# Attention of the last transformer block: keys on partitions, four heads per quad on row groups, maxima from a first pass, normalisation behind the value product

### What does this kernel compute?

```python
q, k, v = jnp.split(layer_norm(x, ln1_w) @ c_attn_w.T, 3, axis=-1)   # 12 heads of 16
scores = jnp.einsum('bhqd,bhkd->bhqk', q, k) * (1.0 / math.sqrt(D))
scores = jnp.where(causal, scores, -jnp.inf)
att = jax.nn.softmax(scores, axis=-1)
y = jnp.einsum('bhqk,bhkd->bhqd', att, v)
x = x + y.transpose(0, 2, 1, 3).reshape(B, T, C) @ c_proj_w.T
x_ln = layer_norm(x, ln2_w)      # then a mixture of 8 experts, top 2, capacity 190
```

### Which lines change?

Work is now image by image, without a loop. A bank set of four ("quad", aligned to banks 0 to 3 or 4 to 7, `ring.align`) holds one m of three, with the four heads g of row groups 0, 32, 64 and 96 in one bank each.

- Pass one (`row_scores`): the scores as before with queries on partitions, but with the four heads of a quad next to each other in the program: four masks of 284 columns, four products of 95 columns, four of 189. DVE reduces a whole quad by two instructions (380 and 756 columns) into `nmx`. Nothing else is done with these scores.
- `maxima`: PE multiplies `nmx` by minus the identity (`nid`), which lays the negated maxima along the queries on partition 32g+16, and DVE adds them to the q tile (`subtract_maxima`). The k tile has ones on that partition, from a bias row of `wq2`.
- Pass two (`column_scores`): keys on partitions, with 17 rows per head, so that the maxima are subtracted in the product: four masks of 250 columns, four products of 189 columns with 128 keys, four of 61 with the other 61 keys. ACT exponentiates a quad by one instruction of 1000 columns and writes `PT`, which the value product reads as it is. The 36 transposes of an image, their copies, the read-out of sums and the multiplications on POOL are gone.
- The value matrix has a column of ones, so the value product (`weighted`) also gives the sums. `y_rows` transposes the result back to tokens on partitions (six transposes per image), DVE divides (`normalise`), `y_columns` transposes again (four), and `projected` projects with two parts of 96 rows rather than three of 112.
- v32 has a buffer for each of the four images; DVE clears all four and `nmx`, sets the ones and makes `nid` before PE may begin (`v_set`). The copy to `xb` is gone. 14 products with the identity (`spin`) stand ahead of the transposes of ln3. bn_stats of layernorm 7 moves into the residual add.

```diff
-                    for g in range(4):
-                        r = slice(32 * g, 32 * g + AD)
-                        pA, pB = take(("SA", s, g), i), take(("SB", s, g), i)
-                        te.matmul(pA[0:QT, 0:474], identb[0:QT, 0:QT], maskA[:, :], start=True, stop=False, skip_group_check=True)
-                        te.matmul(pB[0:QT, 0:378], identb[0:QT, 0:QT], maskB[:, :], start=True, stop=False, skip_group_check=True)
-                        for m in range(3):
-                            te.matmul(pA[0:QT, m * QT:(m + 1) * QT], qk[s][r, m, 0:QT], qk[s][r, 3 + m, 0:QT], start=False, stop=True, skip_group_check=True)
...
+            def row_scores(i):
+                q = qk[i % 2]
+                te.wait_ge(*ring.done(("q2", i, 2)))
+                for m in range(3):
+                    ps = quad("S", i, m)
+                    for g in range(4):
+                        te.matmul(ps[g][0:QT, 0:QT + N], identb[0:QT, 0:QT], maskS[:, :], **scale1)
+                    for g in range(4):
+                        r = slice(32 * g, 32 * g + AD)
+                        te.matmul(ps[g][0:QT, 0:QT], q[r, m, 0:QT], q[r, 3 + m, 0:QT], **more)
+                    for g in range(4):
+                        r = slice(32 * g, 32 * g + AD)
+                        mm = te.matmul(ps[g][0:QT, QT:QT + N], q[r, m, N - QT:N], q[r, 3 + m, :], **more)
+                    mm.then_inc(bank_full, 4)
+
+            def maxima(i):
+                te.wait_ge(*ring.done(("S", i, 2, 3)))
+                for z, ms in enumerate(((0, 1), (2,))):
+                    ps = take(("mT", i, z))
+                    for q, m in enumerate(ms):
+                        te.matmul(ps[:, q * N:q * N + QT], nmx[i % 2][:, 0, m, :], nid, start=True, stop=True)
+                        mm = te.matmul(ps[:, q * N + N - QT:(q + 1) * N], nmx[i % 2][:, 1, m, :], nid, start=True, stop=True)
+                    mm.then_inc(bank_full, 1)
+
+            def column_scores(i):
+                q = qk[i % 2]
+                te.wait_ge(*ring.done(("mT", i, 1)))
+                for m in range(3):
+                    ps = quad("T", i, m)
+                    for g in range(4):
+                        te.matmul(ps[g][:, 0:KT], identb[:, :], maskT[:, :], **scale1)
+                    for g in range(4):
+                        r = slice(32 * g, 32 * g + AD + 1)
+                        te.matmul(ps[g][:, 0:N], q[r, 3 + m, 0:128], q[r, m, :], **more)
+                    for g in range(4):
+                        r = slice(32 * g, 32 * g + AD + 1)
+                        mm = te.matmul(ps[g][0:K1, N:KT], q[r, 3 + m, 128:N], q[r, m, 128:N], **more)
+                    mm.then_inc(bank_full, 4)
...
+            te.wait_ge(v_set, 1)
+            qkv_part(0)
+            row_scores(0)
+            qkv_part(1)
             te.wait_ge(*loaded("moe"))
+            for i in range(B):
+                maxima(i)
+                if i >= 1:
+                    y_rows(i - 1)
+                if i + 1 < B:
+                    row_scores(i + 1)
+                column_scores(i)
+                if i + 2 < B:
+                    qkv_part(i + 2)
+                if i >= 1:
+                    y_columns(i - 1)
+                weighted(i)
+                if i >= 1:
+                    projected(i - 1)
+            y_rows(B - 1)
+            y_columns(B - 1)
+            projected(B - 1)
...
+            for i in range(B):
+                st(ve.memset(v32[i], 0.0))
             for s in range(2):
-                st(ve.memset(v32[s], 0.0))
-            own()
...
+            def row_maxima(i):
+                for m in range(3):
+                    full(("S", i, m, 3))
+                    src = quad(("S", i, m, 0))
+                    ve.tensor_reduce(nmx[i % 2][:, 0, m, AD:128:32], src[0:QT, :, 0:QT], X, ALU.max)
+                    ve.tensor_reduce(nmx[i % 2][:, 1, m, AD:128:32], src[0:QT, :, QT:QT + N], X, ALU.max).then_inc(emptied_v, 4)
```

More of the change, by code:

```diff
@@ L32 @@
 QT = 95
+K1 = N - 128
+KT = N + K1
 BANKS = 8
@@ new lines, in y_rows, with y_columns @@
+            def y_rows(i):
+                te.wait_ge(*ring.done(("ya", i, 1)))
+                for z in range(2):
+                    ps = take(("yt", i, z))
+                    for m in range(3):
+                        mm = te.transpose(ps[0:QT, m * 128:(m + 1) * 128], yr[:, m, z * (N - QT):z * (N - QT) + QT], ident[:, :])
+                    mm.then_inc(bank_full, 1)
+            def y_columns(i):
+                te.wait_ge(*ring.done(("yt", i, 1)))
+                ps = take(("yb", i))
+                for z in range(2):
+                    for k in range(2):
+                        c0 = k * N + z * (N - QT)
+                        mm = te.transpose(ps[0:DH, c0:c0 + QT], yq[:, z, k * DH:(k + 1) * DH], ident[0:QT, 0:QT])
+                mm.then_inc(bank_full, 1)
@@ new lines, in qk_out, with weights_out @@
+            def qk_out(i):
+                for z, ms in enumerate(((0, 1), (3, 4), (2, 5))):
+                    ps = full(("q2", i, z))
+                    dst = qk[i % 2][0:113, ms[0]:ms[1] + 1:ms[1] - ms[0], :]
+                    ac.activation(dst, ps[0:113, 0:2 * N].rearrange("p (q n) -> p q n", q=2), ACT.Copy).then_inc(emptied_s, 1)
+            def weights_out(i):
+                for m in range(3):
+                    full(("T", i, m, 3))
+                    ac.activation(PT[:, m, :, :], quad(("T", i, m, 0))[:, :, 0:KT], ACT.Exp, scale=float(AD) ** -0.5).then_inc(emptied_s, 4)
@@ L1025, in _ @@
+            qk_out(1)
+            for i in range(B):
+                weights_out(i)
+                if i + 2 < B:
+                    qk_out(i + 2)
+                if i >= 1:
+                    yb_out(i - 1)
+                y_out(i)
+            yb_out(B - 1)
             ac.wait_ge(var_ready, 7)
@@ L1052, in full, with quad, layernorm @@
                 return psum[ring.bank(key)]
+            def quad(key):
+                c0 = ring.bank(key) * BANK
+                return banks[:, c0:c0 + 4 * BANK].rearrange("p (g n) -> p g n", g=4)
             def bc(ap, shape):
                 return ap.unsqueeze(len(ap.shape)).to_broadcast(shape)
-            def layernorm(var_n, src=h, dst=xn):
-                for t in range(NT):
-                    st(ve.bn_stats(bn[:, t, :], src[:, t, :]))
-                own()
+            def layernorm(var_n, src=h, dst=xn, stats=True):
+                if stats:
+                    for t in range(NT):
+                        st(ve.bn_stats(bn[:, t, :], src[:, t, :]))
+                    own()
                 for t in range(NT):
@@ L1518, in _, with v_out @@
-            residual("cp", h2)
-            layernorm(7, h2, xn)
+            for i in range(B):
+                st(ve.memset(v32[i][:, :, :, AD], 1.0))
+            ve.tensor_scalar(nid, ident[0:QT, 0:QT], -1.0, None, ALU.mult).then_inc(v_set, 1)
+            own()
+            def v_out(i):
+                ps = full(("v2", i))
+                ve.tensor_copy(v32[i][:, 0, :, 0:AD], ps[:, 0:D].rearrange("p (h d) -> p h d", h=AH))
+                ve.tensor_copy(v32[i][0:K1, 1, :, 0:AD], ps[0:K1, D:2 * D].rearrange("p (h d) -> p h d", h=AH)).then_inc(emptied_v, 1)
@@ new lines, in normalise @@
+            def normalise(i):
+                for z in range(2):
+                    ps = full(("yt", i, z))
+                    heads = ps[0:QT, 0:384].rearrange("p (m g n) -> p m g n", m=3, g=4)
+                    st(ve.reciprocal(rcs[:, z, :, :], heads[:, :, :, AD]))
+                    own()
+                    ve.tensor_tensor(yq[:, z, :].rearrange("p (m g d) -> p m g d", m=3, g=4), heads[:, :, :, 0:AD],
+                                     rcs[:, z, :, :].unsqueeze(3).to_broadcast([QT, 3, 4, AD]), ALU.mult).then_inc(emptied_v, 1)
@@ new lines, in add_projected @@
+            def add_projected(i):
+                ps = full(("cp", i))
+                for q, t in enumerate(CP[i]):
+                    it = ve.tensor_tensor(h2[:, t, :], ps[0:TT, q * D:(q + 1) * D], h2[:, t, :], ALU.add)
+                it.then_inc(emptied_v, 1)
+                ve.wait_ge(*ring.done(("cp", i)))
+                for t in CP[i]:
+                    st(ve.bn_stats(bn[:, t, :], h2[:, t, :]))
+            v_out(0)
+            row_maxima(0)
+            v_out(1)
+            for i in range(B):
+                subtract_maxima(i)
+                if i >= 1:
+                    normalise(i - 1)
+                if i + 1 < B:
+                    row_maxima(i + 1)
+                if i + 2 < B:
+                    v_out(i + 2)
+                if i >= 1:
+                    add_projected(i - 1)
```

268 lines of the change are left out of this document (122 added, 146 removed).

### Where does the old version spend its time?

One profiled execution on the slowest core, in us unless ns is written; L12 is line 12 of the kernel. 1 busy time (PEld: TensorE's weight loads), 2 busy tenths in 40 slices (PEclk: granted clock), 3 DMA queues, 4 the chain that ended last, 5 costly groups with the idle time before them and its releaser, 6 DMA issues.

```text
span 638.7 us, 9285 instructions
## 1 busy us (share of the span) xinstructions
PE 564.8 (88%) x3321; PEld 503.3 (79%) x3321; DVE 261.5 (41%) x758; ACT 212.3 (33%) x529; POOL 106.2 (17%) x104
## 2 busy tenths in 40 slices
PE   6999899999899999999999785999999964599990
PEld 5768889576889999999997685868977854499990
DVE  1731924165673333333335975334344445122112
ACT  3041523223714444444423423355356220011220
POOL 0020000020002222121210000016005330672221
PEclk9886958668996999999999796855875675599996
DMA  8950000000000122222231100000000040164424
GB/s 271 258 122 1 2 1 0 1 1 1 1 1 19 62 89 92 92 92 92 92 111 37 38 1 0 1 2 0 1 0 0 1 142 5 32 182 136 151 60 116
DMA packets 19772, 36.82 MB, mean 58 GB/s; under 512 B 6581, under 2 KB 13828, under 8 KB 18718
## 3 DMA queue, kind: packets, MB, share of 16 engines
q1 hardware_dynamic: 17182, 34.49, 17.7%
q0 software_dynamic: 2560, 1.93, 1.2%
HBM read 32.75 MB, written 4.07 MB: 58 GB/s over the span
## 4 chain that ended last, share of the span: by engine, by line
PE 55%; issue 25%; DVE 10%; POOL 5%; DMA 2%; ACT 2%; SPq 0%; POOLq 0%; ACTq 0%; DVEq 0%
PE bank L426 34%; PE bank L767 4%; POOL wB L1621 4%; PE bank L756 3%; PE bank L753 3%; PE bank L512 1%; PE bank L754 1%; PE bank L750 1%; PE bank L779 1%; PE bank L444 1%; DMA big<-yd 1%; DVE lg L1377 1%; ACT xT L989 1%; DVE big L1367 1%; PE bank L554 1%
## 5 line engine op out<-in xcount | busy, mean ns | idle before, releaser
L426 PE MATMUL bank<-raw,big 128*126 128x192 f32 (+1 forms) x480 | 79.9, 326 | 0.0
L426 PEld LDWEIGHTS bank<-raw,big 128*126 128x126 f32 (+1 forms) x480 | 78.2, 178 | 0.0
L426 PE MATMUL bank<-xS,wA 128*128 128x378 f32 x288 | 66.6, 339 | 0.5 <-POOL wB L1621 0.5
L1351 DVE TENSOR_TENSOR big<-bank,big 128x378 f32<-128x378 f32 x48 | 26.5, 552 | 66.8 <-PE bank L426 47.6
L1621 POOL TENSOR_TENSOR wB<-raw,wA 128x768 fp32r<-128x768 f32 x16 | 28.7, 1815 | 148.6 <-ACT wA L950 148.6
L426 PEld LDWEIGHTS bank<-xS,wA 128*128 128x128 f32 x288 | 51.1, 189 | 1.4 <-issue 1.4
L426 PE MATMUL bank<-xS,wB 128*128 128x378 f32 x192 | 48.8, 335 | 0.0
L956 ACT ACTIVATE big<-bank 128x378 f32<-128x378 f32 x48 | 23.2, 487 | 63.1 <-PE bank L426 63.1
L431 PE MATMUL bank<-ident 128*128 128x128 f32 x266 | 37.2, 307 | 4.7 <-ACT lg L973 4.0
L431 PEld LDWEIGHTS bank<-ident 128*128 128x128 f32 x266 | 36.5, 223 | 5.6 <-ACT lg L973 4.5
L426 PE MATMUL bank<-big,raw 96*128 96x190 f32 x192 | 34.5, 342 | 2.4 <-issue 2.4
(11 more groups left out here) (374 smaller groups left out, 1063.9 us busy)
## 6 DMA issues: line engine op xcount, KB each, us to landing
raw<-in_fgu SPq DMA_DIRECT2D x8, 1152.0 KB, 5.1
raw<-in_mfc SPq DMA_DIRECT2D x8, 576.0 KB
raw<-in_mpj SPq DMA_DIRECT2D x8, 576.0 KB, 4.6
big<-in_w SPq DMA_DIRECT2D x5, 576.0 KB, 7.0
raw<-in_fdn SPq DMA_DIRECT2D x8, 288.0 KB, 5.2
big<-in_p SPq DMA_DIRECT2D x3, 432.0 KB, 4.8
yd<-big SPq DMA_DIRECT2D x1, 1134.0 KB
xd<-xn SPq DMA_DIRECT2D x2, 567.0 KB
```

The costliest lines, as they stand in the source:

```text
L426: mm = te.matmul(o, l, r, start=first and k == 0, stop=last and k == len(pairs) - 1)
L1351: ve.tensor_tensor(aT[s][:, m, u * HALF:(u + 1) * HALF], ps[:, 0:HALF], sg[:, 3 * u + m, :], ALU.mult).then_inc(emptied_v, 1)
```

### How long did it take before?

| | |
|---|---|
| median of 3 runs | 634.9 us |
| profiled execution, its own time | 640.52 us |
| its span | 638.7 us |
| mean granted clock of TensorE | 0.82 |
| busy: PE, DVE, ACT, POOL | 88%, 41%, 33%, 17% of the span |
| the stage, first projection to last residual add | 394.3 to 515.2 us |

### Faster or slower?

Change in run time: -4.1%.

The changed kernel takes 612.1 us, the median of 4 runs (607.3 to 617.9), where the kernel before took 635.1 on the same chip: ratio 0.959, 95% interval 0.954 to 0.965. Its profiled execution took 611.0 us (span 609.2), against 640.5 (638.7) before. The forecast was 598, with a range of 588 to 625: right in sign, and 14 us too low in size. Medians and ranges here are over all runs of a kernel, while ratios leave out runs that lie over 1.5% above its fastest.

What follows compares the result with a forecast made beforehand. PE was taken as the bound: 120.5 us of stage work, some 75 at half clock. Start 396.9 + work 70 + cold start 3.5 + waits 8.4 + DVE's end 1.5 = 480.3, against 516.9; 634.9 less 36.6 gives 598 us, range 588 to 625.

Steps and rivals of the forecast that it cites:

- rival 1: Attention stage: clock falls among an image's row scores, +8 us each, one to three times; 606 to 622, centre 612; chance 0.22.
- Full clock nearly throughout: Attention stage: PE at full clock from the first projection on, after a cold start; 598 us, range 590 to 605; chance 0.60.
- Rival 2: Attention stage: clock falls with the first row scores and rises only inside projections; slower, 641 to 653 us; chance 0.08.
- Rival 3: Score products: row groups not four at once; two at once 605 us, chance 0.07; one at a time 625, chance 0.03.
- Four at once: Score products: four row groups run side by side, so one m of row scores takes 1.31 us.
- DVE's and ACT's prices: Score quads: DVE reductions at 1.1 ns a column, 0.55 and 0.96 us; ACT's exponential of 1000 columns 1.05 us.
- PE's waits: Attention stage after the start: 4.2 us for DVE's reductions, 1.4 and 2.8 in the last image, together 8.4 us.
- The projections of image 2: Projections ahead of image 2's scores: 32 records at full clock, 5.25 us, as for every image.
- The last projection: Output projection at the stage's end: full clock, 0.169 us a record; 24 records for six tiles, 4.1 us.
- The value product: Value product per quad: scaled by columns from the old one, 0.475·250/285 = 0.42 us; three are 1.3 us an image.
- Column scores: Pass two: 2000 cycles, 0.83 us, plus 0.36 for changes between mask and row group; three quads are 3.6 us an image.
- the work itself shrinks by only 8 us: PE's attention work at full clock: about 78 us before, 70 after, so the larger part of the gain comes from the clock.

Runs made afterwards that it cites:

- after_again: The changed kernel again, unedited, on another chip: 614.7 us, ratio 0.964 against the kernel before.
- before_pairs: The kernel before with score products of two row groups interleaved, all else as before: 619.2 us, ratio 0.973.
- value128: The changed kernel with the second value product over all 128 rows rather than 61: 610.8 us, ratio 0.952 against the kernel before.
- best_keys: The changed kernel with four repairs, plus the second key tile widened from 61 to 128 keys, the extra ones masked: 591.7 us, ratio 0.925 against the kernel before.
- before_fill: The kernel before with four filler matmuls over all rows ahead of each group's masks: 629.4 us, ratio 0.989.
- pairs_fill: The kernel before with score products of two row groups interleaved and six filler products ahead of each pair's masks: 630.2 us, ratio 0.989.

### Why was the prediction right, and where its sum was off?

The sign and the main steps held, and the profile shows each. The size did not come by them alone. 612.1 us lies outside 590 to 605, the range of the case that was given 0.60, and at the centre of rival 1, which was given 0.22. But in the profiled run rival 1's mechanism is not what made it: the one fall inside the stage came with projections and not among row scores, and cost 3.6 us, not 8. The terms below made the rest, so that the agreement with rival 1's number is luck. In after_again the second fall (441.1) did begin among an image's scores, as rival 1 has it, with the stage 2.2 us longer.

- *Full clock nearly throughout* held from 400.3 us, with one fall inside the stage and one at its end (two inside it in after_again). Rival 2 is out in both profiles of after. Rival 3 is out by the starts of L791. Which part of the change keeps the clock up is not shown: before_pairs, two heads wide and with its transposes, fell to 0.50 within its scores, and no run takes four heads wide and fewer transposes apart. The rows before were also misread there: by the windows, not some 75 but 86 of the 120.5 us ran at half clock, since 7.1 us of the first projections and 4.6 of the value product (502.6 to 507.2) were left out. The sum did not use this number.
- *Four at once.* Four heads of 189 columns took 0.163 us a pass, the time that one takes, and the row quad came out at 1.28 us where 1.31 was forecast with a full factor of four. The 3.07 rather than 4 that the Trainium skill gives ("TensorE: Matmul & The Clock Gate", Part 3) did not come true for these products.
- *DVE's and ACT's prices* by 1.1 ns a column held. After, by groups of line and shape (busy and mean ns):

```profile
L1604 DVE TENSOR_REDUCE big<-bank 95x4 f32<-95x756 f32 x12 | 11.2, 933 | 0.0
L1603 DVE TENSOR_REDUCE big<-bank 95x4 f32<-95x380 f32 x12 | 6.6, 548 | 3.8 <-PE bank L794 3.8
L1104 ACT ACTIVATE big<-bank 128x1000 f32<-128x1000 f32 x12 | 11.9, 1004 | 24.2 <-PE bank L818 24.1
```

  0.55, 0.93 and 1.00 us, against 0.55, 0.96 and 1.05. The set-up held PE until 394.78, 5.9 us into the stage, against 6.2. PE's waits from there to the end of its last projection were taken too high: by the windows they are 2.3 + 3.6 = 5.9 us, against 8.4.

The stage gained 28.7 us rather than 36.6. The terms that were mis-sized:

- *The projections of image 2*, taken as 5.25 us: 8.84, since the clock fell as they began: +3.6.
- *The last projection*, at half clock: 2.94 where 8·0.169 = 1.35 was taken: +1.6.
- *The value product*: 0.70 rather than 0.42 a quad, 12·0.28 = +3.4. It was scaled from the columns of the old one, which had no 61-row half; value128 shows that this is all of it.
- *Column scores*: 1.33 rather than 1.19, 12·0.14 = +1.7; 0.10 of the 0.14 is the change to 61 columns, by best_keys.
- *The table load for the first Exp*, which I had not counted. After's chain (start, us, what), then PE's wait (us in total, times, longest):

```profile
419.79 0.31 PE bank L818 x8
...
420.17 1.28 ACT L1104
...
421.46 1.01 ACT big L1104
...
422.72 0.59 PE bank L812 x4
```

```profile
PE bank L812 <- ACT big L1104: 0.9, 1, 0.9
```

  ACT loads the table only once the first scores are there, and the third quad waits 0.88 us for it. This wait is one of the 5.9 us above and is not added again.

The first four are +10.3. Less the waits (−2.5), the end behind the last projection (1.3 rather than 1.5, −0.2), the set-up (−0.3) and the row quads (12·0.03 = −0.4) that is 6.9, and 7.9 was missing. Smaller terms of PE make up most of the last 1.0: the transposes of y_columns (some 0.46 us an image rather than 0.3, +0.6), the projections of images 1 and 3 (5.5 rather than 5.25 each, +0.5), the other output projections (+0.3), and a cold start that lost 2.9 us rather than 3.5 (−0.6). The profiled execution came out at 611.0 rather than 603.9: 7.9 less the 0.8 that the rest of the span gave. The other half of the miss in the median is no term of the kernel: I took 5.6 us off, since before's profile lay above its median, and after's lies 1.1 below its own.

What was wrong in the reasoning is the line that "the work itself shrinks by only 8 us, and the larger part of the gain must come from the clock". At full clock that is the arithmetic, but it says little of what each half is worth where the other is missing. before_pairs got some 15 us of the stage from packing alone, with most of the scores at 0.50. before_fill got 22.2 us out of the scores by the clock alone and paid 15.8 for it in filler. Of the normalisation moved off POOL only this much is shown: with it in place and the scores at full clock, PE waited 5.6 us for it among the transposes. No run moved it alone, and none took the transposes away alone.

### What carries over to other kernels?

Price packed small matmuls by runs of one weight shape. Here they overlapped across row groups in either order while the weights kept their columns, and a change between 128 and 61, of columns or of rows, cost time, so padding the odd tile to the common shape paid even where it computed more. Filler is work too: subtract it from what the clock gives back, and read which engine the stretch behind waits for before crediting the rest. And a wait for constants ahead of the first matmul costs its length and the clock after it; put it at the first user.

### What did the runs show of the hardware that was not expected?

- A change of 128 to 61 weight columns between products on different row groups took away all overlap (0.76 us a head one after the other at full clock; 4.66 us a quad instead of 1.33, with a fall of the clock in it), and padding it away won 0.12 us a quad where it came once. 128 to 61 rows cost 0.27 us a quad.
- DVE's TENSOR_SCALAR on 126x6 values lasted 2.63 us beside POOL's two MEMSETs (126x2304 and 95x768) and ended with the second, 0.17 without them.
- The granted clock falls at different places in executions of one kernel (424.2 for 6.8 us; 424.0 for 3.4 and 441.1 for 10.2), and one kernel's time spreads by 8 to 11 us. Filler matmuls held it through the scores in one kernel (1.00, before_fill) and not in the first pass of another (0.50, pairs_fill). With PE busy in every row, the kernel before stayed at 0.50 for 37 us of scores and transposes.
- The activation table was loaded after the first Exp's wait, 1.28 us on the path, and not in the idle time ahead of it.
